# Layer-1 attention of a two-layer gated cross-attention kernel: unstacked keys, 64-row score products, late normalisation, and a square moved to ScalarE

## The edit

The stacked key tile and its DMAs go; the high and low parts of the keys stay as the projection leaves them, two heads on 128 rows, in four slots. The scores of a pair are three terms (high by high, high by low, low by high) of 64 rows for each head and half. A query split is one operation for four pairs of heads. The probabilities are transposed as the exponential leaves them; GpSimd spreads the reciprocals of a pair, TensorE transposes them, and VectorE multiplies the value product by them. The square of the weight rounding is taken by ScalarE into a bf16 tile, and the clamp and the rest of the rounding of a piece are in two successive iterations. Some orders of issue differ with it.

```diff
-DIRECT = 2
-K1_SLOTS = 3
+K1_SLOTS = 4
...
-            k1 = sb("k1", [P, K1_SLOTS, 2, SK], F32R, here)
-            k1_hi = sb("k1_hi", [P, SK], F32R, here)
-            k1_lo = sb("k1_lo", [P, SK], F32R, here)
+            k1_hi = sb("k1_hi", [P, K1_SLOTS, SK], F32R, here)
+            k1_lo = sb("k1_lo", [P, K1_SLOTS, SK], F32R, here)
 
             w_raw = sb("w_raw", [P, NMAT, MCOLS], stack=here)
             w_fp4 = sb("w_fp4", [P, NMAT, MCOLS], BF16, here)
             v1 = sb("v1", [P, 2, KC, 4 * DIM1], stack=here)
-            q1_hi = sb("q1_hi", [P, HEADS, P], F32R, here)
-            q1_lo = sb("q1_lo", [P, HEADS, P], F32R, here)
-            w_pow = sb("w_pow", [P, SUB], stack=here)
+            q1_hi = sb("q1_hi", [P, PAIRS, P], F32R, here)
+            q1_lo = sb("q1_lo", [P, PAIRS, P], F32R, here)
+            w_square = sb("w_square", [P, 2, SUB], BF16, here)
...
-            for p in range(PAIRS):
-                if p == DIRECT:
-                    continue
-                slot = p % K1_SLOTS
-                if p >= K1_SLOTS:
-                    sp.wait_ge(S["l1"]["scores"], 2 * (p - K1_SLOTS) + 2)
-                pieces, width = key_moves(p)
-                for piece in range(pieces):
-                    cols = slice(piece * width, (piece + 1) * width)
-                    for part, ready, own in ((k1_hi, G["k1hi"], True), (k1_lo, G["k1lo"], False)):
-                        sp.wait_ge(ready, 2 * p + 2 * (piece + 1) // pieces)
-                        for h in range(2):
-                            at = h * DIM1 if own else (1 - h) * DIM1
-                            sp.dma_start(k1[at:at + DIM1, slot, h, cols].bitcast(F32),
-                                         part[h * DIM1:(h + 1) * DIM1, cols].bitcast(F32)).then_inc(K1S[p], 16)
+            sp.wait_ge(G["k1hi"], 2 * PAIRS)
...
+            def spread_reciprocals(L, g):
+
+                s, n = S[L.name], 0 if L is L0 else 1
+                pool.wait_ge(s["rec"], L.side * (g + 1) if L is L0 else g + 1)
                 if g >= 2:
-                    pool.wait_ge(S["l0"]["pv"], g - 1)
-                pool.tensor_scalar(rec_wide[:, g % 2, :].rearrange("p (h w) -> p h w", w=L0.width),
-                                   rec[:, 0, g * L0.side:(g + 1) * L0.side].unsqueeze(2).to_broadcast(
-                                       [P, L0.side, L0.width]), 1.0, 0.0, ALU.mult, ALU.add
-                                   ).then_inc(S["l0"]["spread"], 1)
+                    pool.wait_ge(s["pv"], g - 1)
+                elif L is L1:
+                    pool.wait_ge(S["l0"]["pv"], L0.groups)
+                pool.tensor_scalar(rec_wide[:, g % 2, :].rearrange("p (h w) -> p h w", w=L.width),
+                                   rec[:, n, g * L.side:(g + 1) * L.side].unsqueeze(2).to_broadcast(
+                                       [P, L.side, L.width]), 1.0, 0.0, ALU.mult, ALU.add
+                                   ).then_inc(s["spread"], 1)
...
-            pool.wait_ge(G["ff0"], 1)
-            pool.memset(q1_lo[:, :, :].bitcast(F32), 0.0).then_inc(G["q1zero"], 1)
-
-            def normalise1(t):
-                pool.wait_ge(S["l1"]["rec"], t + 1)
-                pool.tensor_scalar(probs[:, t % NB, :], probs[:, t % NB, :], rec[:, 1, t:t + 1], 0.0,
-                                   ALU.mult, ALU.add).then_inc(S["l1"]["norm"], 1)
-
-            for t in range(4):
-                normalise1(t)
-
+            spread_reciprocals(L1, 0)
             pool.wait_ge(G["wblkmax"], 2 * NMAT + 1)
             pool.partition_all_reduce(wmax[:, :], wmax_p[:, :], P, RMAX).then_inc(G["gmax"], 1)
             for t in range(HEADS):
-                if 4 <= t + 2 < HEADS:
-                    normalise1(t + 2)
+                if t and t % 2 == 0:
+                    spread_reciprocals(L1, t // 2)
                 for i in QUANT[t]:
...
-                    parts = [(q[:, t, :], k1[:, p % K1_SLOTS, h, :]) for q in (q1_hi, q1_lo)]
+                pe.wait_ge(K0S[p], 64)
+                pe.wait_ge(G["q0lo"], 1 + h + 2 * (p // 4))
                 for half in range(2):
                     cols = slice(half * 512, (half + 1) * 512)
-                    for i, (q, k) in enumerate(parts):
-                        mm = pe.matmul(ps_s[:, t % 2, cols], q, k[:, cols], start=(i == 0),
-                                       stop=(i == len(parts) - 1))
+                    mm = pe.matmul(ps_s[:, t % 2, cols], q0[:, h, p, :], k0[:, p, cols], start=True, stop=True)
+                mm.then_inc(s["scores"], 1)
...
+            def scores1(p):
+
+                s, slot = S["l1"], p % K1_SLOTS
+                if p:
+                    pe.wait_ge(s["max"], 2 * p)
+                pe.wait_ge(G["k1lo"], 2 * p + 2 if p else 4)
+                pe.wait_ge(G["q1lo"], p // 4 + 1)
+                terms = ((q1_hi, k1_hi), (q1_hi, k1_lo), (q1_lo, k1_hi))
+                for half in range(2):
+                    cols = slice(half * 512, (half + 1) * 512)
+                    for i, (q, k) in enumerate(terms):
+                        for h in range(2):
+                            rows = slice(h * DIM1, (h + 1) * DIM1)
+                            mm = pe.matmul(ps_s[:, h, cols], q[rows, p, :], k[rows, slot, cols], start=(i == 0),
+                                           stop=(i == len(terms) - 1))
                 mm.then_inc(s["scores"], 1)
...
-                pe.wait_ge(s["exp" if L is L0 else "norm"], t + 1)
+                pe.wait_ge(s["exp"], t + 1)
...
-                    if L is L0 and not own:
+                    if not own:
                         pe.wait_ge(s["spread"], g + 1)
                         mm = pe.transpose(divisors, rec_wide[:, g % 2, :], T["ident"][:, :])
...
+            def attention1(meanwhile, last):
+                scores1(0)
+                meanwhile()
+                for t in range(HEADS):
+                    if t % 2 == 0 and t // 2 + 1 < PAIRS:
+                        scores1(t // 2 + 1)
+                    turn_probs(L1, t)
+                    for unit in MIDST[t]:
+                        fill(L1, unit)
+                    if t >= L1.side:
+                        weigh_values(L1, t // L1.side - 1, L1.chunks[t % L1.side])
+                    for unit in LATE[t]:
+                        fill(L1, unit)
                     last(t)
-                weigh_values(L, L.groups - 1, range(KC))
+                weigh_values(L1, L1.groups - 1, range(KC))
...
-                if p >= 1:
-                    keys_stacked(act, p - 1)
-                act.activation(k1_hi[:, half * 512:(half + 1) * 512], bank, ACT.Copy).then_inc(G["k1hi"], 1)
+                if p >= K1_SLOTS:
+                    act.wait_ge(S["l1"]["scores"], p - K1_SLOTS + 1)
+                act.activation(k1_half(k1_hi, p, half), bank, ACT.Copy).then_inc(G["k1hi"], 1)
 
             def take_early(p, halves=range(2)):
                 for half in halves:
                     act.wait_ge(G["k1"], 2 * p + half + 1)
-                    if p < DIRECT:
-                        high_keys1(p, half, early_bank(p, half))
-                        continue
-                    for h in range(2):
-                        ins = act.activation(keys_direct(half, h, True), early_bank(p, half)[h * DIM1:(h + 1) * DIM1, :],
-                                             ACT.Copy)
-                    ins.then_inc(G["k1hi"], 1)
+                    high_keys1(p, half, early_bank(p, half))
...
+            def high_queries1(n):
+                act.wait_ge(G["q1"], n + 1)
+                act.activation(q1_four(q1_hi, n), ps_t[:, n, :], ACT.Copy, scale=D ** -0.5).then_inc(G["q1hi"], 1)
+
+            def square_weights(i):
+                m, j = divmod(i, MCOLS // SUB)
+                act.wait_ge(G["wclamped"], i + 1)
+                if i >= 2:
+                    act.wait_ge(G["wgrid"], i - 1)
+                act.activation(w_square[:, i % 2, :], w_raw[:, m, j * SUB:(j + 1) * SUB], ACT.Square,
+                               scale=SQUARE ** 0.5).then_inc(G["wsquare"], 1)
...
+                copy_turned(L1, t)
                 if t + 2 < HEADS:
                     exponentials(L1, t + 2)
-                copy_turned(L1, t)
                 for unit in MIDST[t]:
                     take(unit)
+                for i in QUANT[t - 1] if t else []:
+                    square_weights(i)
...
+            def reciprocals1(p):
+                dve.wait_ge(S["l1"]["exp"], 2 * p + 2)
+                dve.reciprocal(rec[:, 1, 2 * p:2 * p + 2], den[:, 1, 2 * p:2 * p + 2]).then_inc(S["l1"]["rec"], 1)
...
+                then(dve.tensor_copy(attn[:, g, :], divisors))
+                if L is L0 and g == L0.groups - 1:
+                    meanwhile0()
+                    dve.wait_ge(s["pv"], g + 1)
+                ins = dve.tensor_tensor(attn[:, g, :], weighed, attn[:, g, :], ALU.mult)
                 if L is L0:
-                    then(dve.tensor_copy(attn[:, g, :], divisors))
```

(111 more changed lines are left out.)

98 lines of the change are left out of this document (19 added, 79 removed).

## The program it belongs to

```python
# x: 2 x 512 x 256; ctx: 2 x 1024 x 256; 16 heads; layer 1 has head size 64
x = x + tanh(g_xattn[0]) * L0_xattn(layernorm(x), ctx, ctx, mask, ...)      # head size 16
x = x + tanh(g_ffn[0])   * L0_ffn(layernorm(x), ternary_weight, bias, act_scale)
x = x + tanh(g_xattn[1]) * L1_xattn(layernorm(x), ctx, ctx, fside, Wq, Wk, Wv, Wp)
x = x + tanh(g_ffn[1])   * L1_ffn(layernorm(x), gate_w, up_w, down_w, s_in, s_in_down)

def L1_xattn(queries, keys, values, attn_bias, Wq, Wk, Wv, Wp):
    q, k, v = (split_heads(a @ W.T, 16, 64) for a, W in ((queries, Wq), (keys, Wk), (values, Wv)))
    scores = einsum('bhqd,bhkd->bhqk', q, k) * 256 ** -0.5 + attn_bias
    out = einsum('bhqk,bhkd->bhqd', softmax(scores, -1), v)
    return merge_heads(out) @ Wp.T

def fake_quant_nvfp4(x, global_scale):      # of the layer-1 feed-forward: weights and activations
    xb = blocks_of_16(x)
    sc8 = clip(amax(abs(xb)) / 6 * global_scale, 0, 448).astype(float8_e4m3)
    a = clip(abs(xb) / (sc8 / global_scale), 0, 6)
    return sign(xb) * FP4_VALS[digitize(a, FP4_MIDS)] * (sc8 / global_scale)
```

## The kernel as it stood

| | before |
|---|---|
| median of 3 runs (lowest, highest) | 215.94 us (215.22, 216.27) |
| span of the profiled execution (slowest core) | 214.8 us |
| TensorE busy | 184.6 us (86%) |
| VectorE busy | 170.9 us (80%) |
| ScalarE busy | 119.4 us (56%) |
| GpSimd busy | 87.5 us (41%) |
| DMA packets | 9092, 23.03 MB |

### Its profile

One profiled execution on the slowest core, in us unless ns is written; L12 is line 12 of the kernel. 1 busy time (PEld: TensorE's weight loads), 2 busy tenths in 40 slices (PEclk: granted clock), 3 DMA queues, 4 the chain that ended last, 5 costly groups with the idle time before them and its releaser, 6 DMA issues.

```text
span 214.8 us, 4253 instructions; the slowest of 8 cores (210.9 to 214.8 us)
## 1 busy us (share of the span) xinstructions
PE 184.6 (86%) x1620; PEld 152.5 (71%) x1620; DVE 170.9 (80%) x327; ACT 119.4 (56%) x208; POOL 87.5 (41%) x81
## 2 busy tenths in 40 slices
PE   7459899999999999799399988998996768998953
PEld 6127787777777898678388876876885657885951
DVE  3026899889998868896578999997999999585981
ACT  5233889999752579695416655346565434066320
POOL 7018540007578300422037347755377786200120
PEclk9967999999999999999969999999999796999995
DMA  5852979699792726035224422344720000000000
GB/s 146 170 186 58 206 178 209 146 311 355 259 322 122 175 61 157 2 69 129 50 52 98 98 60 64 76 98 101 203 90 5 0 0 3 0 0 3 3 0 24
DMA packets 9092, 23.03 MB, mean 107 GB/s; under 512 B 1776, under 2 KB 2800, under 8 KB 8176
## 3 DMA queue, kind: packets, MB, share of 16 engines
q1 hardware_dynamic: 8640, 22.55, 39.2%
q10 hardware_dynamic: 432, 0.20, 0.3%
HBM read 11.09 MB, written 0.13 MB: 52 GB/s over the span
## 4 chain that ended last, share of the span: by engine, by line
DVE 37%; PE 35%; issue 11%; ACT 8%; DMA 7%; SPq 1%; POOL 0%; DVEq 0%; ACTq 0%
PE ps_o L691 8%; PE ps_t L589 7%; DVE t_probs L1143 6%; DMA t_ctxT<-ctxT_dram 5%; PE ps_j L583 5%; PE ps_s L643 4%; DVE t_k_lo L1234 3%; DVE t_w_pow L1409 3%; DVE t_w_raw L1400 3%; ACT t_q_hi L1054 2%; DMA t_k<-t_k_lo 2%; PE ps_s L845 2%; PE ps_s L722 2%; DVE t_wblk L1253 2%; PE ps_j L572 2%
## 5 line engine op out<-in xcount | busy, mean ns | idle before, releaser
L906 ACT ACTIVATE t_probs<-t_probs,t_negmax 128x1024 f32<-128x1024 f32 x32 | 36.9, 1152 | 6.6 <-DVE t_negmax L1143 6.4
L509 POOL TENSOR_SCALAR t_probs<-t_probs,t_rec 128x1024 f32<-128x1024 f32 x16 | 19.4, 1212 | 49.8 <-DVE t_rec L1151 42.6
L691 PE MATMUL ps_o<-t_pt,t_v 128*64 128x128 f32 (+1 forms) x448 | 26.6, 288 | 6.0 <-issue 5.9
L589 PE MATMUL ps_t<-t_ident,t_probs 128*128 128x128 f32 x216 | 31.1, 284 | 0.8 <-DVE t_pt L1160 0.6
L589 PEld LDWEIGHTS ps_t<-t_ident,t_probs 128*128 128x128 f32 x216 | 26.0, 145 | 5.6 <-DVE t_pt L1160 1.5
L918 ACT ACTIVATE t_pt<-ps_t 128x512 f32<-128x512 f32 x43 | 24.1, 594 | 8.7 <-PE ps_t L589 8.4
L691 PEld LDWEIGHTS ps_o<-t_pt,t_v 128*64 128x64 f32 (+1 forms) x448 | 19.7, 131 | 10.9 <-issue 9.8
L583 PE MATMUL ps_j<-t_wv_hi,t_ctx_hi 128*128 128x256 f32 x60 | 18.9, 316 | 6.9 <-DVE t_k_lo L1234 5.7
L1143 DVE CUSTOM_DVE_ANT_0 t_probs<-ps_s,t_mask_bias 128x1024 f32<-128x1024 f32 x16 | 19.4, 1220 | 2.3 <-PE ps_s L643 2.2
L1143 DVE CUSTOM_DVE_ANT_0 t_probs<-ps_s,t_fside 128x1024 f32<-128x1024 f32 x16 | 19.3, 1212 | 0.0
L1028 ACT ACTIVATE t_v<-ps_j 128x512 f32<-128x512 f32 x15 | 9.0, 597 | 17.9 <-PE ps_j L583 17.9
(11 more groups left out here) (238 smaller groups left out, 426.6 us busy)
## 6 DMA issues: line engine op xcount, KB each, us to landing
t_k<-t_k_hi SPq DMA_DIRECT2D x36, 128.0 KB, 2.4
t_k<-t_k_lo SPq DMA_DIRECT2D x36, 128.0 KB, 2.4
t_w_raw<-w_ff_dram SPq DMA_DIRECT2D x3, 1024.0 KB, 11.1
t_wk<-wk_dram SPq DMA_DIRECT2D x1, 1024.0 KB, 8.4
t_wq<-wq_dram SPq DMA_DIRECT2D x1, 1024.0 KB, 7.8
t_wv<-wv_dram SPq DMA_DIRECT2D x1, 1024.0 KB, 10.9
t_k<-t_k_hi SPq DMA_DIRECT2D x4, 256.0 KB, 3.6
t_k<-t_k_lo SPq DMA_DIRECT2D x4, 256.0 KB, 4.5
```

Source lines behind the costliest of these rows:

```text
L509: pool.tensor_scalar(probs[:, t % NB, :], probs[:, t % NB, :], rec[:, 1, t:t + 1], 0.0, ALU.mult, ALU.add).then_inc(S["l1"]["norm"], 1)
L589: mm = pe.transpose(bank[:, i * P:(i + 1) * P], piece, eye)
L691: mm = pe.matmul(weighed[j * w:(j + 1) * w, :], values, pt[:, g % 2, j, c, :], start=(c == 0), stop=(c == KC - 1), skip_group_check=True)
L906: act.activation(probs[:, t % NB, :], probs[:, t % NB, :], ACT.Exp, scale=-1.0, bias=negmax[:, n, t:t + 1], accum_out=den[:, n, t:t + 1]). ...
```

## A guess before measuring

VectorE was taken to pace the loop over heads, then TensorE. About 8 us of TensorE's idle time plus 2.7 us of its work made 11 us: 215.9 - 11 = 205 us, range 199 to 211 us.

## Measured

The edit saved 3.5% of the run time.

The changed kernel takes 208.49 us (median; 207.91 to 209.96) against 216.0 us before (four runs here, three in the table above): a ratio of 0.9645, 95% interval 0.961 to 0.968, or 7.5 us less.

The account below looks back on a forecast made before the run.

Parts of the forecast that it names:

- The main cause: the square: Loop over heads: twelve weight-rounding squares of 1.47 us, 17.6 us in all, leave VectorE for ScalarE, nearly all on the path.
- the relief of VectorE as a whole: Loop over heads: with VectorE unloaded, about 8 of TensorE's 12.7 us of idle time were to go.
- TensorE's lighter scores: Score products: 1.4 us per pair instead of 1.9 us, saving 3.7 us, less 1 us for divisor transposes: 2.7 us.
- the new keys and queries: Start of the attention: whole-tile query splits and missing key transfers shorten it; nothing extra counted.
- a shorter start: Start of the attention: shortened by query splits and missing key transfers, with nothing extra counted.
- GpSimd's hold on VectorE: VectorE's 128x512 addition in the loop, 1.29 us against 0.65 us near the end, shrinks if GpSimd slows it.
- The rival that was named: Attention loop: products do not overlap, engines alternate, half the VectorE gain lost: about 220 us; chance of slower 0.06.
- The second limb: Scores of two heads at a time with two score buffers make TensorE and VectorE alternate, about 1.5 us per pair.
- the likeliest case: Whole kernel: 215.9 - 11 = 205 us, with a range of 199 to 211 us.

## Looking back

### Why the prediction held in total and missed in its parts

**The total.** Forecast 205 us, in a range of 199 to 211 us; measured 208.5 us. The gain is 7.5 us where 11 us were forecast. That the time lies in the range is partly luck: one part gave more than was put on it and the others took away where they were to give, and the two errors go opposite ways.

**The main cause: the square.** VectorE paced the loop of the kernel before, busy 9.8 us of 10, and twelve squares of 1.47 us left it. Moving the squares alone to ScalarE (into a bf16 tile, with each piece's rounding split over two iterations) and leaving everything else as before took the kernel to 203.9 us, a ratio of 0.940: 13.0 us. So all of the gain, and more, is this one part. How much of it the split alone would give was not tried. The forecast had this step right in kind. It put about 8 us of TensorE's idle time on the relief of VectorE as a whole, out of 12.7 us that could go at most.

**The step that failed: what the rest of the change does.** The forecast added 2.7 us of gain for TensorE's lighter scores and nothing for the new keys and queries. In fact all the rest together, on top of the moved square, costs 5.3 us. In the stretch from the start of layer 1 to the output projection of one core, TensorE's idle time falls from 13.9 us to 6.8 us with the square alone, but only to 9.7 us with the whole change: 4.2 us of idle time went where about 8 us were forecast. The scores did get lighter, but by 0.27 us for a pair of heads (1.59 us instead of 1.86 us) where 0.5 us were forecast: six rows of two products at 0.23 us would be 1.4 us, but the first row and the last each hold TensorE for 0.33 or 0.34 us. The transposes behind these products take 0.15 us more than before, and the divisor transpose takes 0.26 us. That leaves nothing of it in the loop.

**Scores two heads at a time, in the loop.** Their other price was not in the sum. Key and value projections share one PSUM bank. With scores for every head, scores and transposes (1.80 us) cover the 1.40 us in which ScalarE and VectorE drain the keys. With scores for both heads at once, every second head has only the transposes (0.87 us) there. Two heads take 12.65 us instead of 11.71 us; 0.54 us of the difference is TensorE's idle time there, and 0.26 us more is a value projection that takes 1.69 us after that wait and 1.43 us without one. The order of issue does not mend it: with the value product moved into that place it was 12.66 us, because the exponential then held the bank, and with the exponential moved behind the copy of the values as well it was 12.60 us, because the value projection's own 0.67 us of draining came out. Scores for each head separately on the unstacked keys were not tried, so that the pairing alone makes the gap is read from these chains and not shown by a run that undoes it.

**Scores two heads at a time, at the start.** The forecast expected a shorter start and counted nothing. Up to iteration 4 of the loop, layer 1 takes 2.7 us longer than before on one core, 44.3 us, and 41.6 to 45.6 us over the eight cores, against 40.4 to 41.5 us with the square alone. Two score buffers and one product for both mean that the third head's maximum waits for the second pair, which stood behind two value projections. VectorE idles 4.0 us for it, and up to 6.7 us on cores with the lower clock. With the second pair's scores ahead of the last of those projections the kernel took 206.4 us, a ratio of 0.953 against 0.9645. Part of the cost is TensorE's clock: after a wait of 2.05 us, core 2 was granted 0.50, the 1.2 GHz level, from 82 to 88 us, and four of the eight cores fell below 1.00 there. With the square alone TensorE's longest wait there was 1.2 us, all eight cores were granted 1.00, and the third maximum came 16.9 to 17.1 us after the start of layer 1 on every one. In the changed kernel it came at 18.5 or 18.6 us on the four cores that kept their clock, and at 19.8 to 21.2 us on the others.

**GpSimd's hold on VectorE.** The forecast left open whether GpSimd slows VectorE's additions. It does, in the changed kernel too. VectorE and then GpSimd, in order of time:

```profile
171.65 0.77 DVE L1373 SCALAR_TENSOR_TENSOR t_w_raw<-t_w_square,t_w_raw 128x512 f32<-128x512 bf16 x1
172.45 1.43 DVE L1377 SCALAR_TENSOR_TENSOR t_w_raw<-t_w_square,t_w_raw 128x512 f32<-128x512 bf16 x1
```

```profile
171.85 1.49 POOL L466 TENSOR_TENSOR t_w_raw<-t_w_raw,t_wblk 128x512 f32<-128x512 f32 x1
```

The operation that began first kept its 0.77 us. The one that began while GpSimd was at work took 1.43 us, and ended 0.54 us after GpSimd did at 173.34 us. The Trainium skill, page "SBUF — State Buffer", section "SBUF: two separate sides", says that a VectorE operation with two SBUF inputs and a GpSimd operation that reads SBUF take the pair of ports they share as an exclusive lock, whichever starts first; the trace agrees, with 0.77 us for the first comer and 1.43 us for the other. Taking GpSimd's normalisation pass away is not the main cause: with the pass still in place, the square alone gave the 13.0 us. But the hold is about half of what the squares cost. With the squares put back into the changed kernel, eight took 0.69 us and four 1.43 us, while all twelve of the kernel before took 1.43 to 1.51 us. By 0.69 us each, an estimate from these rows, 9.4 of the squares' 17.6 us were waiting for GpSimd. What the kernel before gains when only the pass goes was not run.

**The parts do not add up, and should not.** With the squares back on VectorE and all the rest of the change in place the kernel took 212.7 us (ratio 0.980), and there a square costs 0.94 us on average. So the rest gives 2.0% while the squares are on VectorE; the traces suggest that this is the GpSimd pass and its hold, but no run separates them from the new keys and scores. And it costs 2.4 points once the squares are gone and TensorE sets the pace.

**The rival that was named.** The way to a slower kernel, at about 220 us, had two limbs: 64-row products that do not overlap, and scores of two heads at a time that make TensorE and VectorE alternate. Its own terms (7.5 us, 1.5 us for each of eight pairs, and half of the 8 us lost) do not add up to 220 us but to about 231 us. The 64-row products of two heads overlap (a row of two every 0.23 us), so the first fell. The Trainium skill, page "TensorE: Matmul & The Clock Gate", section "Part 3: Packing small matmuls — row/col tiling", says that products in different row groups of the array run at the same time, and the trace agrees with those 0.23 us. The second limb is right in part. At the start the two score buffers do make the engines wait on each other. In the loop the wait is another one, for the bank that key and value projections share, at 0.8 us a pair where 1.5 us were named. Such a term belonged in the sum of the likeliest case.

**What stays open.** With the second pair's scores ahead, the value product first in odd heads and the exponential behind the copy of the values, the kernel took 205.1 us (ratio 0.947, 0.941 to 0.953), so most of what was given back can be had by order alone. This interval overlaps that of the square alone (0.9375 to 0.9427). The profiled runs show a loss and a gain of equal size behind it. On five of the eight cores, layer 1 up to iteration 4 takes 38.2 us where one core of the kernel with the square alone takes 41.5 us, the next eight heads take 47.2 us against 44.2 us, and up to the output projection both kernels take 104 us. On the other three cores it is 1.5 us more. The forecast expected the shorter start, and it was there to be had. One reason for it is to be read from the chain of the kernel with the square alone, though no run isolates it: GpSimd's all-reduce of the weight maxima starts 4.39 us after its input is ready, and GpSimd's last normalisation pass ended only 1.2 us before the input was ready; in the changed kernel GpSimd had long been idle, and the all-reduce starts 0.14 us after its input.

### What to carry to other kernels

When one engine paces a loop, price each part of a change against the engine that will pace it afterwards: here the part that unloads VectorE gave 13.0 us, and the parts that seemed to relieve TensorE as well cost 5.3 us on top of it. Look, too, at what an operation costs undisturbed: a square of 0.69 us stood in the budget at 1.47 us, because GpSimd held it up every time. Grouping two units into one issue also removes one of the pieces that hide the draining of a shared bank and shortens the look-ahead by one unit; write down what stands between two users of each bank, in us, before and after. And if moving the waiting piece only brings another wait of the same length, look for everything that has to be covered in that iteration, not for the one wait that the chain shows.

### What was not expected of the hardware

- All eight cores of a run had the same wait of 2.04 or 2.05 us on TensorE, which ended between 80 and 84 us. From 82 to 88 us the granted clock was then 0.50, 0.52, 0.68 and 0.77 on four of them and 1.00 on the other four. The third maximum came 18.5 to 18.6 us after the start of layer 1 on the latter, at 19.8 us on the core with 0.77 and at 21.2 us on the remaining three.
- The partition all-reduce shows as 0.38 us of work on GpSimd, but with silence before and after it: 6.25 us and 6.86 us in the run with normalisation ahead of the transposes, 5.63 us and 7.09 us with the square alone. In the changed kernel the next operation had its input 6.5 us before it began. From the end of GpSimd's work ahead of the all-reduce to the start of its work behind it, 13.5 us pass in the first of these runs and 13.1 us in the second.
- A square of 128x512 on VectorE takes 0.69 us or 1.43 us and little in between. In the kernel before all twelve were of the long kind; with the same squares in the changed kernel four of twelve were.
